# A signal for each block of the sum into y in a Mamba recurrence, and a scan that waits for its own block

## The diff under test

GpSimd's four adds into y now each raise the semaphore `y_added` by one, where the last of the four raised it by one for the step. In the first chunk, where GpSimd adds one block only, that add raises it by four. Each scan waits for its own block of the step two behind, where the first scan of a step waited for all four. The other waits on this semaphore are scaled by four.

```diff
@@ more_loads @@
-                sp.wait_ge(s["y_added"], chunks * NS)
+                sp.wait_ge(s["y_added"], chunks * NS * DB)
@@ scan @@
             def scan(c, n, m):
+                at_least(dve, s["y_added"], (c * NS + n - 2) * DB + m + 1)
                 if m == 0:
-                    at_least(dve, s["y_added"], c * NS + n - 1)
                     if c * NS + n - 1 <= NS:
                         at_least(dve, s["y_summed"], c * NS + n - 1)
@@ gated @@
-                dve.wait_ge(s["y_added"], (c + 1) * NS)
+                dve.wait_ge(s["y_added"], (c + 1) * NS * DB)
@@ add_y @@
                 if n == 0:
                     pool.wait_ge(s["y_begun"], (c + 1) * DB)
                 else:
-                    pool.wait_ge(s["y_added"], c * NS + n)
-                for m in range(DB) if c > 0 else range(len(FIRST_Y), DB):
-                    last = nc.gpsimd.tensor_tensor(y[:, m, :], y[:, m, :], h[:, n % 2, m, :], ALU.add)
-                last.then_inc(s["y_added"], 1)
+                    pool.wait_ge(s["y_added"], (c * NS + n) * DB)
+                if c == 0:
+                    m = len(FIRST_Y)
+                    nc.gpsimd.tensor_tensor(y[:, m, :], y[:, m, :], h[:, n % 2, m, :], ALU.add).then_inc(s["y_added"], DB)
+                    return
+                for m in range(DB):
+                    nc.gpsimd.tensor_tensor(y[:, m, :], y[:, m, :], h[:, n % 2, m, :], ALU.add).then_inc(s["y_added"], 1)
```

## The program it belongs to

```python
A_bar = jnp.exp(delta[..., None] * A)
Bx = delta[..., None] * Bm[:, :, None, :] * xb[..., None]
def step(h, inp):
    a_t, bx_t, c_t = inp
    h = a_t * h + bx_t
    y_t = jnp.sum(h * c_t[:, None, :], axis=-1)
    return (h, y_t)
...
y = y + xb * Dp
out = y * jax.nn.silu(z) @ W_out
```

## The kernel as it stood

| what | value |
|---|---|
| median of 3 runs | 3572.87 us |
| the profiled execution, its span | 3574.86 us, 3573.1 us |
| TensorE busy | 3336.3 us, 93% |
| VectorE busy | 2791.7 us, 78% |
| ScalarE busy | 2194.6 us, 61% |
| GpSimd busy | 1447.5 us, 41% |
| scan (VectorE, L1441), 512 of them | 1279 ns mean, 655.1 us in all |
| product with B (VectorE, L1430), 256 + 256 | 692 and 693 ns mean |
| product with C (GpSimd, L1679), 512 | 1335 ns mean, 667.0 us in all |
| add into y (GpSimd, L1690), 464 | 1304 ns mean, 591.0 us in all |

### Its profile

How to read it: one execution, slowest core, us unless ns; L and a number is a source line. 1 busy time by engine, 2 the same in 40 slices (tenths; PEclk the granted TensorE clock), 3 DMA queues, 4 the chain that set the end, 5 groups by cost and what they waited for, 6 DMA issues and landing times.

```text
span 3573.1 us, 41204 instructions
## 1 busy us (share of the span) xinstructions
PE 3336.3 (93%) x14436; PEld 1534.5 (43%) x14436; DVE 2791.7 (78%) x3439; ACT 2194.6 (61%) x3638; POOL 1447.5 (41%) x1222
## 2 busy tenths in 40 slices
PE   6669999999999999999799999999999999998998
PEld 3225655555555565556423222222222222322765
DVE  6999899989998998854388888888888888881444
ACT  5456666766666666522277777777777777776121
POOL 2679899999999999950000000000000000000110
PEclk8779999999999999999899999999999999999999
DMA  3112222222323222241120000000000000000010
GB/s 116 33 39 70 81 74 84 86 89 71 110 65 116 65 90 85 81 136 57 46 68 19 18 12 18 19 19 19 19 19 19 18 13 17 19 10 7 24 35 29
DMA packets 108225, 180.28 MB, mean 50 GB/s; under 512 B 13896, under 2 KB 81720, under 8 KB 99456
## 3 DMA queue, kind: packets, MB, share of 16 engines
q1 hardware_dynamic: 108032, 177.82, 15.8%
HBM read 151.69 MB, written 26.08 MB: 50 GB/s over the span
## 4 chain that ended last, share of the span: by engine, by line
PE 46%; DVE 2%; ACT 1%; issue 1%; ACTq 0%; DVEq 0%
PE ps L1931 14%; PE ps L1921 13%; PE ps L1908 11%; PE ps L1993 3%; PE ps L2002 3%; DVE tile_max L2112 2%; ACT probs L2051 1%; PE ps L1975 1%; PE ps L1940 1%; PE ps L1967 0%; PE ps L1915 0%; ACT x3T L2065 0%; PE ps L1984 0%; DVE lnf_stats L73 0%; DVE ysum L88 0%
## 5 line engine op out<-in xcount | busy, mean ns | idle before, releaser
L2112 DVE TENSOR_REDUCE tile_max<-ps 128x1 f32<-128x1024 f32 x976 | 1150.0, 1220 | 244.4 <-PE ps L1908 244.4
L2051 ACT ACTIVATE probs<-ps 128x512 f32<-128x512 f32 x2048 | 1106.4, 598 | 378.9 <-PE ps L1921 377.3
L1441 DVE TENSOR_TENSOR_SCAN vals<-stacks,state,ps 128x512 f32<-128x512 f32 x512 | 655.1, 1279 | 94.4 <-POOL heads_v L1690 26.7
L1679 POOL TENSOR_TENSOR vals<-vals,c_sb 128x512 f32<-128x512 f32 x512 | 667.0, 1335 | 142.7 <-DVE state L1446 134.6
L1921 PE MATMUL ps<-stacks 101*128 101x512 bf16 x2048 | 701.0, 382 | 20.8 <-ACT probs L2051 9.0
L1690 POOL TENSOR_TENSOR heads_v<-heads_v,vals 128x512 f32<-128x512 f32 x464 | 591.0, 1304 | 8.8 <-ACT heads_v L1032 0.4
L1908 PE MATMUL ps<-stacks 99*128 99x512 bf16 x1952 | 582.9, 379 | 0.0
L227 POOL COPY heads_v<-vals 128x256 f32<-128x256 f32 x32 | 12.7, 402 | 1354.1 <-PE ps L1931 1332.1
L1931 PE MATMUL ps<-probs,heads_v 128*32 128x512 f32 x4096 | 545.3, 605 | 0.0
L1921 PEld LDWEIGHTS ps<-stacks 101*128 101x128 bf16 x2048 | 195.5, 96 | 654.1 <-ACT probs L2051 422.3
L810 PE MATMUL ps<-e_w,hid 128*128 128x256 f32 x2048 | 457.3, 381 | 19.4 <-DVE x_tok L1527 15.0
(11 more groups left out here) (229 smaller groups left out, 3000.8 us busy)
## 6 DMA issues: line engine op xcount, KB each, us to landing
e_w<-in_e_w SPq DMA_DIRECT2D x64, 1024.0 KB, 7.1
c_sb<-scratch_c SPq DMA_DIRECT2D x128, 256.0 KB, 3.4
stacks<-scratch_q SPq DMA_DIRECT2D x192, 64.0 KB
stacks<-scratch_k SPq DMA_DIRECT2D x192, 64.0 KB
scratch_q<-parts SPq DMA_DIRECT2D x16, 384.0 KB, 4.4
scratch_k<-parts SPq DMA_DIRECT2D x14, 384.0 KB, 4.5
xr<-scratch_x SPq DMA_DIRECT2D x10, 512.0 KB, 4.2
xn_tok<-in_x SPq DMA_DIRECT2D x8, 512.0 KB, 5.0
```

The costliest lines, as they stand in the source:

```text
L1441: v.tensor_tensor_scan(h[:, n % 2, m, :], decay[:, n % 2, m, :], ps[:, 0, :], state[:, n, m:m + 1], ALU.mult, ALU.add).then_inc(s["h_ready ...
L1679: last = nc.gpsimd.tensor_tensor(h[:, n % 2, m, :], h[:, n % 2, m, :], c_sb[:, n % C_RING, :], ALU.mult)
L2051: fn(probs[:, step % 2, qc, :], ps[:, S_BANK[i], :], ACT.Exp)\
L2112: v.tensor_reduce(tile_max[:, t, half:half + 1], ps[:, at:at + PAIR, :].rearrange("p a n -> p (a n)"), AX.X, ALU.max).then_inc(s["max_read ...
```

## Timing with the edit

About level: a run takes 0.23% less time than it did.

The changed kernel takes 3563.88 us (median of 8 runs, 3559.48 to 3565.83); the kernel before, on the same chip, 3572.66 us (3570.3 to 3573.33). The ratio is 0.9977 with a 95% interval of 0.9968 to 0.9987: 8.8 us, 0.23% faster. The two profiled executions have spans of 3573.1 and 3564.1 us, so the profile of after shows 9.0 us.

The account below looks back on a forecast made before the run. It took no engine alone as setting the pace, with GpSimd and VectorE held together by the state's two buffers. A 6 us gain over six chunks, less 1 us for timing shifts, made 5 us: 3568 us, range 3560 to 3576.

Parts of the forecast that it names:

- faster by over 0.2%: Whole kernel: the outcome of a gain above 0.2%, given a chance of 0.33, against 0.56 within 0.2% and 0.11 slower.
- its main term: Recurrence: VectorE's lead shortens GpSimd's later waits, about 1 us a chunk, 6 us over six chunks between first and last.
- nearly all of the scan's waits would vanish: Recurrence: 10.8 us of waits in the middle 900 us, and 3.61 and 3.02 us near the end, all under 3.7 us.
- a lead is worth something only where GpSimd later runs dry: Middle 900 us: a scan's lead pays only where GpSimd waits for VectorE, 38.5 us in all.
- a third to a half of the scan's waits: Middle of the recurrence: share of 10.8 us over five chunks taken as gain, about 1 us a chunk.
- the waits of 3.61 and 3.02 us near the end bring nothing: End of the recurrence: no gain by themselves, since VectorE waits for the last sum anyway, 1.05 us before the gated product.
- counted nothing for the further waits on VectorE: Ahead of the scans: 384 more waits cost 0, standing in the 0.69 us in which the product runs.
- the strongest way to be slower: GpSimd's adds: each signal drains it, 0.05 us for three signals in 112 steps, 17 us, giving 3585 us.

## Afterwards

### Why the prediction was right, and where its steps were wrong

The change lets each of VectorE's scans wait for its own block of GpSimd's sum two states back, where the first scan of a state waited for all four; this is called the finer wait here. The main cause of the 8.8 us lies at one of the 16 states of each chunk, n = 4. VectorE's scan there no longer waits for GpSimd (1.5 to 1.8 us in four of the eight chunks) just before VectorE turns to the convolution of the next chunk, and GpSimd then no longer runs dry two states later (1.9 to 2.2 us in the same four). With the finer wait at that state alone the kernel took 3565.9 us where the kernel before took 3574.3, 8.3 us less; with it at every other state, but not there, 3572.7 us, which is not clear of no change. Two smaller terms work against each other. The last chunk gains: 2.3 us in the trace of the changed kernel, and where it alone had the finer wait the time was 5.0 us less, with an interval of 0.7 to 7.1. The added waits cost: 0.03 us each, and 6.1 us in all when they were put into the kernel before without the finer signals.

- The prediction said 3568 us, 5 us faster, in 3560 to 3576 us, and gave "faster by over 0.2%" one chance in three. Measured were 3563.88 us and 0.23% with an interval of 0.13 to 0.32%. The side and the range held, in part by luck: its main term was too small, and it left out one gain and one cost that offset each other.
- It said that nearly all of the scan's waits would vanish. Right in the middle: of 10.8 us none is left from 400 to 1300 us. Not so at the end, where the wait of 3.61 us went but that of 3.02 us, at the last state, is still 2.93 us.
- It said that a lead is worth something only where GpSimd later runs dry. Right in net: with the finer wait everywhere but at n = 4, none of the scan's waits at other states is left from 400 to 1300 us, and the time is that of before. But this kernel also has the added waits. From the second chunk to the eighth its scans fell back by 0.6 us, and by 7.3 us with the added waits alone. So leads at the other states about paid for the waits.
- It sized this as a third to a half of the scan's waits, about 1 us a chunk, 6 us in all. Too small: in the traces the changed kernel gained 8.6 us from the second chunk to the eighth, net of the cost of the added waits, and 9.6 us with the finer wait at n = 4 alone. The measure was not a share of VectorE's waits. It was the GpSimd wait that the lead removes, 1.9 to 2.2 us at n = 6 in four of the chunks, and it could be read from the trace before: the gain per chunk was 2.1 us in the third, -0.3 in the fourth (its wait of 0.45 us stayed), 2.1 in the fifth, 2.2 in the sixth, 1.9 in the seventh. The second chunk shows the limit of this measure: GpSimd waited 3.97 us at n = 6, the lead did not shorten that (4.06 us), and the chunk gained 0.5 us; why is not shown.
- It said that the waits of 3.61 and 3.02 us near the end bring nothing, since VectorE waits for the last sum anyway. Wrong. With the finer wait in the last chunk alone the kernel took 3569.3 us against 3574.3, though the last sum ended at the same time. The step looked at one of the two engines that VectorE meets there. TensorE was the later one, by 2.5 us at its output product, which needs the gated product and so the last sum. Before that it had waited 6.71 us for a bank that VectorE frees between two scans, and its granted clock had fallen to half in that wait; with that change it waited 3.41 us, the clock stayed up, and the output product came 2.5 us earlier.
- It counted nothing for the further waits on VectorE, three a state, since they stand in the 0.69 us of the product ahead of each scan. Wrong. With the waits alone put into the kernel before, each of blocks 1 to 3 took 0.03 us more from product to scan, and the kernel 6.1 us more. The gap of 0.82 us at block 0, which had the wait, against 0.80 us at the others was in the trace before.
- It named as the strongest way to be slower that each signal makes GpSimd drain, 17 us, from a price of 0.05 us a signal that no row gave. This does not happen: with the signals alone the kernel took 3574.1 us against 3574.3. The true cost lay on the other side of the semaphore, with the engine that waits.

What stays open: how much of the 6.1 us the changed kernel pays, since a lead hides part of it. With two waits a state in place of four the kernel took 3560.6 us against 3574.3, but its interval (0.9954 to 0.9978 of the time of before) overlaps that of the changed kernel (0.9968 to 0.9987), and in the traces only about 2 us of the difference lie in the recurrence. Open too is how much of the 5.0 us of the last chunk is its own: its trace has 2.5 us at the end of the recurrence, and 3.4 us more behind the recurrence, where TensorE's granted clock fell twice in the execution before and not in this one.

### What to carry to other kernels

Where two full engines wait for each other in turns, look for the wait that stands just ahead of a burst of other work: a lead gained there was worth the partner's wait behind the burst in four chunks of this kernel, while leads elsewhere about paid for the waits that made them. Follow the waiting engine to every engine that it serves in program order, as a stall between two scans also held a bank that TensorE needed. And price waits apart from signals: signals at each block were free on GpSimd, and each met wait cost VectorE 0.03 us. Two waits for four blocks gave a lead of 2.5 us, more than the 1.8 us that the scan waited at most in the middle, and the lowest time of all kernels here, though not clear of that with four.

### What the runs showed of the hardware

A wait on a semaphore that was met long before still delayed a VectorE instruction that depends on the one ahead: 0.80 us became 0.83 us from start to start, in each block behind such a wait, in every kernel that had one and in no block without. The kernel with the waits alone took 6.1 us more than the 3574.3 us of before. Further signals on GpSimd's adds did not change their durations (1304 ns before, 1307 ns with the signals alone).

TensorE's granted clock fell to half, 1.2 GHz, during waits of 6.71 us in the kernel before and 4.97 us in the changed one, and the 32 matmuls behind took 8.89 and 9.52 us. Behind waits of 3.41 us (the finer wait in the last chunk alone) and 3.25 us (two waits a state) it was still at 1.00, and the same matmuls took 7.15 and 7.14 us.
